# Softplus and variance operands in a PSUM bank of their own, seven banks for the rest, and new orders on all engines

### Which function is being tuned?

```python
u = _layernorm(z)                                   # over 128 channels
zxbcdt = u @ in_proj_w.T                            # z gate 256 | x 256, B 64, C 64 | dt 8
xc = silu(depthwise_conv4(xBC) + conv_b)
dt = jax.nn.softplus(dt + dt_bias)                  # 8 heads
y = _ssm_scan(x, dt, -exp(A_log), Bm, Cm) + D * x   # h = h*exp(dt*A) + dt*x (x) B ; y = h . C
yg = y * silu(z_gate)
yn = yg * rsqrt(mean(yg**2) + 1e-5) * ssm_norm_w
z = z + wn_linear(yn @ out_proj_w.T)
h = _layernorm(z)
out = z + wn_linear(gelu(wn_linear(h)))
```

### What does the change do?

Bank 7 of PSUM is taken out of the rotation and holds small operands for VectorE: `p_vb` (v again), `p_va` and `p_vs` (intermediate sums of softplus), `p_amat` (the table of A), and constants (`p_one`, `p_eps`, `p_own`). The operations of softplus and the two layer norm variances are rewritten so that one of their operands or their result lies there. Softplus is summed in another order: `rounded` makes (1+e)-1, `positive` makes max(v,0) minus it, `positive_sum` adds e, and `step_size` adds the logarithm. There are two more VectorE operations a step than before. `right_rows` becomes a scalar_tensor_tensor with `p_own`. The other seven banks are dealt out anew, the waits follow, and the bodies of TensorE, ScalarE, VectorE, GpSimd and the DMA queue have new orders.

```diff
-        UT, HT, F1 = 1, 7, 7
-        X_BANK, BC_BANK, Z_BANK = (4, 1), 6, (5, 6)
-        CB, XT_BANK, D_BANK, Y_BANK = (2, 3), (3, 0), (4, 6, 2, 0), (3, 7)
-        SS, OUT, F2, V_BANK, CS = 2, 0, 5, 2, 0
+        UT, HT, F1 = 1, 2, 3
+        X_BANK, BC_BANK, Z_BANK = (4, 2), 3, (0, 4)
+        CB, XT_BANK, D_BANK, Y_BANK = (2, 6), (1, 5), (0, 4, 5, 0), (2, 5)
+        SS, OUT, F2, V_BANK, CS = 0, 3, 6, 0, 1
...
+        p_vb, p_va, p_vs, p_amat, p_one = (ps[:, 7, n * HD:(n + 1) * HD] for n in range(5))
+        p_eps, p_own = ps[:, 7, 6 * HD:6 * HD + 4], ps[:, 7, 7 * HD:7 * HD + 1]
...
             def variance_in(x):
-                dve.tensor_scalar(ve1[:, :], mv1[:, :, 1], EPS1, None, ALU.add).then_inc(ve1_d, 1)
+                dve.tensor_tensor(ve1[:, :], mv1[:, :, 1], p_eps, ALU.add).then_inc(ve1_d, 1)
             def variance_mid(x):
-                dve.tensor_scalar(ve2[:, :], mv2[:, :, 1], EPS1, None, ALU.add).then_inc(ve2_d, 1)
+                dve.tensor_tensor(ve2[:, :], mv2[:, :, 1], p_eps, ALU.add).then_inc(ve2_d, 1)
             def add_bias(x):
-                dve.tensor_tensor(four(vb[:, :]), four(p_v), dtb[:, :].unsqueeze(1).to_broadcast([P, 4, HEADS]), ALU.add).then_inc(v_d, 1)
+                for v in (vb[:, :], p_vb):
+                    ins = dve.tensor_tensor(four(v), four(p_v), dtb[:, :].unsqueeze(1).to_broadcast([P, 4, HEADS]), ALU.add)
+                ins.then_inc(v_d, 1)
             def one_more(x):
-                dve.tensor_scalar(vu[:, :], ve[:, :], 1.0, None, ALU.add).then_inc(vu_d, 1)
+                dve.tensor_tensor(vu[:, :], ve[:, :], p_one, ALU.add).then_inc(vu_d, 1)
-            def rounding(x):
-                dve.scalar_tensor_tensor(out=vr[:, :], in0=vu[:, :], scalar=-1.0, in1=ve[:, :],
-                                         op0=ALU.add, op1=ALU.subtract).then_inc(vr_d, 1)
+            def rounded(x):
+                dve.scalar_tensor_tensor(out=vw[:, :], in0=ve[:, :], scalar=1.0, in1=p_one,
+                                         op0=ALU.add, op1=ALU.subtract).then_inc(vw_d, 1)
             def positive(x):
-                dve.scalar_tensor_tensor(out=vx[:, :], in0=vb[:, :], scalar=0.0, in1=vl[:, :],
-                                         op0=ALU.max, op1=ALU.add).then_inc(vx_d, 1)
+                dve.scalar_tensor_tensor(out=p_va, in0=p_vb, scalar=0.0, in1=vw[:, :],
+                                         op0=ALU.max, op1=ALU.subtract).then_inc(va_d, 1)
+            def positive_sum(x):
+                dve.tensor_tensor(p_vs, p_va, ve[:, :], ALU.add).then_inc(vs_d, 1)
             def step_size(x):
-                dve.tensor_tensor(dt[:, x.s, :], vx[:, :], vr[:, :], ALU.subtract).then_inc(dt_d, 1)
+                dve.tensor_tensor(dt[:, x.s, :], p_vs, vl[:, :], ALU.add).then_inc(dt_d, 1)
             def right_rows(x):
-                dve.tensor_scalar(qr[:, :], q[:, :].bitcast(FP), own[:, 1:2], own[:, 0:1], ALU.mult, ALU.add).then_inc(qr_d, 1)
+                dve.scalar_tensor_tensor(out=qr[:, :], in0=q[:, :].bitcast(FP), scalar=own[:, 1:2],
+                                         in1=p_own.to_broadcast([P, P]), op0=ALU.mult, op1=ALU.add).then_inc(qr_d, 1)
...
             def decays(x, turn):
                 if turn == 1:
+                    held(pe.wait_ge, conv_d[0], x.n * 2 + 4, 2 * QUADS)
+                    pe.wait_ge(e_a[0], x.n + 1)
+                    pe.wait_ge(e_a[2], x.n + 1)
...
```

More of the change, by code:

```diff
@@ L819, in sequence_block @@
         sq, sqs = sb("sq", [P, 2, 2, 2, P]), sb("sqs", [P, 4, P])
-        vb, vabs, ve, vu, vr, vl, vx = (sb(n, [P, HD]) for n in ("vb", "vabs", "ve", "vu", "vr", "vl", "vx"))
-        dt, dta, amat = sb("dt", [P, 2, HD]), sb("dta", [P, 2, P]), sb("amat", [P, HD])
+        vb, vabs, ve, vu, vw, vl = (sb(n, [P, HD]) for n in ("vb", "vabs", "ve", "vu", "vw", "vl"))
+        dt, dta = sb("dt", [P, 2, HD]), sb("dta", [P, 2, P])
         hi4, q, qr = sb("hi4", [P, P], FR), sb("q", [P, P], FR), sb("qr", [P, P])
@@ L856, in sequence_block @@
             sems("tap_a", 3), sems("tap1_a", 3), sems("xs_a", 2), sems("zs_a", 2), sems("e_a", 4), sems("sq_a", 2))
-        st1_d, mv1_d, ve1_d, v_d, vu_d, vr_d, vx_d, dt_d, dta_d, hi4_d, q_d, qr_d = (
-            sem(n) for n in ("st1_d", "mv1_d", "ve1_d", "v_d", "vu_d", "vr_d", "vx_d", "dt_d", "dta_d", "hi4_d", "q_d", "qr_d"))
+        st1_d, mv1_d, ve1_d, v_d, vu_d, vw_d, va_d, vs_d, dt_d, dta_d, hi4_d, q_d, qr_d = (
+            sem(n) for n in ("st1_d", "mv1_d", "ve1_d", "v_d", "vu_d", "vw_d", "va_d", "vs_d", "dt_d", "dta_d",
+                             "hi4_d", "q_d", "qr_d"))
         rsv_d, z2_d, st2_d, mv2_d, ve2_d, fin_d = (
@@ L921, in body @@
                     store(f)
+                if c:
+                    load(zres, c, zresb_p, zres_in)
             pipeline(sp, QUADS, body)
@@ L1016, in body @@
             def body(at):
-                a, b, c, d, e = at(0), at(1), at(2), at(3), at(4)
+                b, c, d, e, f = at(1), at(2), at(3), at(4), at(5)
+                if e:
+                    add_squares(e, 1)
+                if d:
+                    left(d)
+                if e:
+                    add_squares(e, 0)
                 if d:
                     right(d)
+                if f:
+                    add_fc2b(f)
                 if e:
[L1021 to L1024, removed]
+                    add_ffb(e)
+                    root_y(e)
                 if c:
+                    add_tap(c, 2)
+                if b:
+                    root_in(b)
+                    center_u(b)
+                if e:
+                    center_h(e)
+                if b:
+                    scale_u(b)
+                if c:
+                    add_tap(c, 1)
                     add_tap(c, 0)
                 if e:
[L1028 to L1042, removed]
                     root_mid(e)
@@ L1062, in turn_u @@
             def turn_u(x):
[L1063 to L1067, removed]
+                at_ends(pe.wait_ge, dtx_d[0], x.n - 1, QUADS)
+                at_ends(pe.wait_ge, e_a[0], x.n - 1, QUADS)
+                at_ends(pe.wait_ge, e_a[3], x.n - 1, QUADS)
+                at_ends(pe.wait_ge, q_d, x.n - 1, QUADS)
                 at_ends(pe.wait_ge, ut_a, x.n, QUADS)
@@ L1129, in cross @@
                 pe.wait_ge(e_a[2], x.n + 1)
+                held(pe.wait_ge, ht_a, x.n - 1, QUADS)
+                at_ends(pe.wait_ge, conv_d[1], x.n * 2 + 4, 2 * QUADS)
+                at_ends(pe.wait_ge, gate_d[0], x.n, QUADS)
+                at_ends(pe.wait_ge, ht_a, x.n - 2, QUADS)
+                at_ends(pe.wait_ge, m_d[0], x.n, QUADS)
+                at_ends(pe.wait_ge, m_d[1], x.n, QUADS)
+                at_ends(pe.wait_ge, tap1_a[1], x.n + 2, QUADS)
+                at_ends(pe.wait_ge, tap_a[1], x.n + 2, QUADS)
                 pe.wait_ge(bc_a, x.n + 1)
@@ L1231, in project_out @@
             def project_out(x):
-                at_ends(pe.wait_ge, dtx_d[1], x.n + 2, QUADS)
-                at_ends(pe.wait_ge, e_a[3], x.n + 1, QUADS)
-                at_ends(pe.wait_ge, q_d, x.n + 2, QUADS)
+                held(pe.wait_ge, conv_d[2], x.n * 2 + 6, 2 * QUADS)
+                held(pe.wait_ge, tap1_a[2], x.n + 3, QUADS)
+                held(pe.wait_ge, tap_a[2], x.n + 3, QUADS)
+                at_ends(pe.wait_ge, conv_d[2], x.n * 2 + 4, 2 * QUADS)
+                at_ends(pe.wait_ge, gl_a, x.n - 1, QUADS)
+                at_ends(pe.wait_ge, tap1_a[2], x.n + 2, QUADS)
+                at_ends(pe.wait_ge, tap_a[2], x.n + 2, QUADS)
+                at_ends(pe.wait_ge, z2_d, x.n, QUADS)
                 for pair in range(2):
@@ L1243, in turn_h @@
             def turn_h(x):
[L1244 to L1247, removed]
+                held(pe.wait_ge, conv_d[1], x.n * 2 + 8, 2 * QUADS)
+                held(pe.wait_ge, tap1_a[1], x.n + 4, QUADS)
+                held(pe.wait_ge, tap_a[1], x.n + 4, QUADS)
+                at_ends(pe.wait_ge, conv_d[1], x.n * 2 + 6, 2 * QUADS)
+                at_ends(pe.wait_ge, gate_d[0], x.n + 2, QUADS)
                 at_ends(pe.wait_ge, ht_a, x.n, QUADS)
+                at_ends(pe.wait_ge, m_d[0], x.n + 2, QUADS)
+                at_ends(pe.wait_ge, m_d[1], x.n + 2, QUADS)
+                at_ends(pe.wait_ge, tap1_a[1], x.n + 3, QUADS)
+                at_ends(pe.wait_ge, tap_a[1], x.n + 3, QUADS)
                 pe.wait_ge(hn_p, x.n + 1)
@@ L1254, in ffn1 @@
             def ffn1(x):
-                at_ends(pe.wait_ge, ht_a, x.n + 1, QUADS)
+                held(pe.wait_ge, z2_d, x.n + 2, QUADS)
+                at_ends(pe.wait_ge, conv_d[2], x.n * 2 + 8, 2 * QUADS)
+                at_ends(pe.wait_ge, gl_a, x.n, QUADS)
+                at_ends(pe.wait_ge, tap1_a[2], x.n + 4, QUADS)
+                at_ends(pe.wait_ge, tap_a[2], x.n + 4, QUADS)
+                at_ends(pe.wait_ge, z2_d, x.n + 1, QUADS)
                 pe.wait_ge(ht_a, x.n + 1)
@@ L1270, in body @@
```

(158 more changed lines are left out.)

187 lines of the change are left out of this document (78 added, 109 removed).

### What does the profiler show before the change?

One profiled execution on the slowest core, in us unless ns is written; L12 is line 12 of the kernel. 1 busy time (PEld: TensorE's weight loads), 2 busy tenths in 40 slices (PEclk: granted clock), 3 DMA queues, 4 the chain that ended last, 5 costly groups with the idle time before them and its releaser, 6 DMA issues. The chain is left out here.

```text
span 4241.4 us, 95736 instructions
## 1 busy us (share of the span) xinstructions
PE 3784.6 (89%) x31687; PEld 2670.8 (63%) x31687; DVE 3655.2 (86%) x9220; ACT 3104.0 (73%) x4884; POOL 2680.8 (63%) x2585
## 2 busy tenths in 40 slices
PE   7898989898889956999999999999999999999997
PEld 4687578658857853655665566655656555655564
DVE  4877678677857856999999999999999999999997
ACT  4445545554554547888888888888888888888886
POOL 0046006403610565888888888888888888888885
PEclk9999999999999987999999999999999999999999
DMA  2024002301310221111111111111111111111110
GB/s 92 12 63 162 6 14 93 134 1 51 118 71 12 73 82 40 46 43 48 45 45 43 48 47 43 43 48 47 43 46 46 47 43 48 44 46 43 48 44 28
DMA packets 235489, 222.81 MB, mean 53 GB/s; under 512 B 18480, under 2 KB 169776, under 8 KB 235312
## 3 DMA queue, kind: packets, MB, share of 16 engines
q1 hardware_dynamic: 235312, 220.49, 16.5%
HBM read 136.54 MB, written 67.11 MB: 48 GB/s over the span
## 5 line engine op out<-in xcount | busy, mean ns | idle before, releaser
L1406 ACT ACTIVATE g_emat<-g_ps 128x1024 f32<-128x1024 f32 x512 | 494.2, 1018 | 175.8 <-PE g_ps L1198 175.4
L1530 DVE SCALAR_TENSOR_TENSOR g_acc<-g_ps,g_conv_w,g_acc 128x504 f32<-128x504 f32 (+1 forms) x768 | 543.1, 735 | 86.6 <-ACT g_acc L1338 71.3
L1612 DVE TENSOR_TENSOR g_mmat<-g_emat,g_ps 128x1024 f32<-128x1024 f32 x512 | 599.7, 1213 | 1.1 <-PE g_ps L1135 1.0
L949 POOL TENSOR_TENSOR g_acc<-g_acc,g_tap 128x508 f32<-128x508 f32 x384 | 489.0, 1274 | 18.9 <-DVE g_acc L1530 18.9
L668 POOL MEMSET f_s_hi<- 128x192 f32 x4 | 1.0, 258 | 661.1 <-PE f_ps L355 661.1
L237 PE MATMUL f_ps<-f_s_hi,f_wf_hi 128*128 128x256 f32 x1152 | 360.3, 313 | 4.9 <-DVE f_s_lo L500 4.9
L1216 PE MATMUL g_ps<-g_mmat,g_dtx 128*32 128x128 f32 x8192 | 277.6, 276 | 64.0 <-issue 54.8
L944 POOL TENSOR_TENSOR g_sqs<-g_sq 128x256 f32<-128x256 f32 x256 | 185.6, 725 | 227.2 <-ACT g_sq L1415 227.2
L435 ACT ACTIVATE f_s_hi<-f_ps 128x384 fp32r<-128x384 f32 x256 | 125.6, 491 | 275.4 <-PE f_ps L225 270.5
L238 PE MATMUL f_ps<-f_s_lo,f_wf_hi 128*128 128x256 f32 x1152 | 326.2, 283 | 0.0
L1216 PEld LDWEIGHTS g_ps<-g_mmat,g_dtx 128*32 128x32 f32 x8192 | 212.4, 109 | 180.7 <-DVE g_mmat L1612 91.0
(11 more groups left out here) (194 smaller groups left out, 12302.3 us busy)
## 6 DMA issues: line engine op xcount, KB each, us to landing
f_xt<-in_x_cols SPq DMA_DIRECT2D x32, 1024.0 KB, 10.6
f_xres<-in_x SPq DMA_DIRECT2D x128, 256.0 KB, 2.7
z<-f_zout SPq DMA_DIRECT2D x128, 256.0 KB, 2.0
g_zin<-z SPq DMA_DIRECT2D x128, 256.0 KB, 2.7
g_zres<-z SPq DMA_DIRECT2D x128, 256.0 KB, 2.8
out<-g_outb SPq DMA_DIRECT2D x128, 256.0 KB, 2.1
g_cb<-g_bc SPq DMA_DIRECT2D x256, 64.0 KB, 2.0
f_wf_raw<-in_w_f SPq DMA_DIRECT2D x1, 576.0 KB, 6.8
```

The costliest lines, as they stand in the source:

```text
L949: pool.tensor_tensor(acc[:, j, :, 1:], acc[:, j, :, 1:], tap1[:, j, :, 0:P - 1], ALU.add).then_inc(add_p[j], 1)
L1406: act.activation(emat[:, g, :].rearrange("p (b n) -> p b n", b=2), ps[:, D_BANK[g]:D_BANK[g] + 2, :], ACT.Exp).then_inc(e_a[g], 1)
L1530: dve.scalar_tensor_tensor(out=acc[:, j, :, k:], in0=four(ps[:, bank, :])[:, :, 0:P - k], scalar=conv_w[:, j, 3 - k:4 - k], in1=acc[:, j, ...
L1612: dve.tensor_tensor(mmat[:, g, :].rearrange("p (h n) -> p h n", h=HEADS), emat[:, g, :].rearrange("p (h n) -> p h n", h=HEADS), scores[g]. ...
```

### How long did it take before?

| | |
|---|---|
| median of the runs | 4256.1 us |
| time of the profiled execution | 4243.18 us |
| its span | 4241.4 us |
| TensorE busy | 3784.6 us, 89% |
| VectorE busy | 3655.2 us, 86% |
| ScalarE busy | 3104.0 us, 73% |
| GpSimd busy | 2680.8 us, 63% |

### What was expected?

The prediction took VectorE to bound the sequence loop, 19.6 of about 20.2 us a pass; of 1.17 us net off VectorE, 0.85 x 128 = 109 us would be saved, giving 4147 us, range 4085 to 4245.

### Did it help?

Change in run time: -2.5%.

The kernel after takes 4148.07 us (median of four runs, 4144.51 to 4155.24), the kernel before 4256.0 us. The ratio is 0.975, with a 95% interval of 0.9737 to 0.9762: 108 us less, or 0.84 us in each of 128 passes. The profiled execution took 4155.24 us.

What follows compares the result with a forecast made beforehand.

Steps and rivals of the forecast that it cites:

- Operations on SBUF wait for GpSimd: VectorE's 1+e, variance and rounding term (925, 556, 536 ns) wait GpSimd out; an operand in PSUM would end that wait.
- 1.17 us of VectorE a pass: Sequence loop: 2.02 us leave VectorE, some 0.52 come back, two added operations cost 0.18 and 0.15; net 150 us.
- VectorE bounds the kernel: Sequence loop: VectorE is busy 971.5 of 1000 us, 19.6 us a pass, idle 0.6, and bounds the kernel.
- TensorE's 18.9 us is the floor: Sequence loop: VectorE's work falls to 18.4 us, below TensorE's 18.9, so not all of the saving reaches the end.
- Saves 0.85 of it, near 19.3 us a pass: Sequence loop: TensorE and VectorE trade places near 19.3 us a pass; 0.85 x 128 = 109 us saved.
- The way to the slower side: Seven banks: TensorE waits, turn 1 of decays for the last convolution tap; 1 us longer a pass gives 4385 us; slower 0.16.

### Why was the prediction right, and where its reasons were not?

The forecast was 4147 us and the time is 4148; the sum came out, through an account of which only parts held.

**"Operations on SBUF wait for GpSimd": right.** Before, the addition 1+e on a 128x32 tile took 925 ns and ended 0.04 us after a GpSimd operation; with an operand in PSUM it takes 179. With three such operands added to the old orders, the wait jumped to the next operation with two SBUF inputs (179 to 976 ns), again ending with GpSimd's. The Trainium skill, "SBUF — State Buffer", section "Who interferes with whom", says that a VectorE operation with two SBUF inputs contends with a GpSimd operation that reads SBUF, that `tensor_scalar` can do so in its two-port modes, and that there the one that issues first keeps the port and the other fully blocks; the 976 ns (two SBUF inputs) and the 925 ns (`tensor_scalar`) agree with it. In which mode that `tensor_scalar` ran, no run here shows.

**"1.17 us of VectorE a pass": near in size, wrong in whose doing.** By means, 1+e (925 to 179 ns), the first variance (556 to 150) and the rounding term (536 to 176) less the added sum (180) and the second addition of the bias (189), with small changes in the others, make 1.1 us; by shares the busy time fell by 0.93 us, from 19.58 to 18.65. But in the new orders with all operands back in SBUF and in their old forms, 1+e took 175 ns and the variance 163. The wait belongs to the moment at which such an operation runs, not to the operation alone. What the PSUM bank spares in those orders are two others, the last sum of softplus (582 to 183) and `right_rows` (716 to 315).

**"VectorE bounds the kernel", and "TensorE's 18.9 us is the floor": both wrong as sums of busy time.** In the old orders with the cheaper operations, VectorE lost 0.5 us of busy time a pass by one move, which would be 59 us, and 3 us were gained (4241.5 to 4238.3). With 0.20 us of VectorE work added to the kernel after it took 4146.4, and with one more product on TensorE 4152.0. TensorE's busy time itself fell to 18.4 us without a product less: a busy share next to 94% was no floor. What was right in it: before, a long piece of VectorE's list, 1+e in it, lies on the chain that closes the pass.

**The main cause.** The new orders gave most of it: with every operand in SBUF and in its old form they alone took 4175.2 us, 78 us less than the kernel before, and the PSUM bank adds 27. They replaced one chain that closes the pass by a shorter one. Before, it went from ScalarE's taps through VectorE's list, delayed by GpSimd at 1+e, to TensorE's mix and x projection and back to the taps, 20.15 us. ScalarE idled on its way: 1.33 us a pass for the decays, 0.36 for 1+e, 0.53 for the x projection. This much is read from the timeline, and no run moved a piece of it alone, so which of the new places broke the old chain stays open. After, it is a loop through three engines: ScalarE's last squares, GpSimd's sum and rows for the decays, TensorE's first turn of decays, output projection, transpose and second turn of decays, ScalarE's last exps (8.93 us up to there), and ScalarE's list back to the squares (10.39 us), 19.32 us in all. 0.83 x 128 = 106 of the 108 us. That this loop sets the pass is shown by one small ScalarE operation put into the kernel after: inside it 4170.7 us, outside it 4148.4. The PSUM operand let `right_rows`, which GpSimd's rows need, end before GpSimd comes to need it: 0.21 us less on the loop, 27 us, and 27 were measured.

**"Saves 0.85 of it, near 19.3 us a pass": right by luck of two errors.** The 19.3 was a guess between VectorE's 18.4 and the pass before, justified by TensorE's busy time. The pass is 19.32 us for another reason. The output projection between the two turns of decays, which the prediction counted as a help to the bank hand-offs, lies on the loop, 1.8 us of it; what the pass would be with it elsewhere, no run shows.

**The way to the slower side** was that seven banks make TensorE wait, above all turn 1 of decays for the last convolution tap. It didn't happen: giving one purpose its eighth bank back changed 4175.2 to 4169.5 us, inside the intervals. But the named hand-off is real, and only about 0.2 us behind the loop: when the squares were put ahead of a table load, to cut the loop, the time stayed (4144.0 us), and turn 1 started 0.06 us behind the last tap.

### What carries over to other kernels?

Where several engines show 90% or more, look for the chain that closes on itself in one pass. Check that no operation on it waits for work outside it; that its pieces add up to the pass proves nothing. Then put one small operation inside it and the same outside. An operation delayed by GpSimd tells of its moment: move it into GpSimd's own waits, or give it a PSUM operand, and look at which operation inherits the wait. Where a second chain is only 0.2 us shorter than the first, as here, cutting the first can give no more than that, and an edit that lengthens the second gives nothing.

### What did the runs show of the hardware that was not expected?

- Small VectorE operations with no dependence follow each other faster than they last: the repeated 128x128 product of 0.28 us delayed its successor by 0.20, and the 128x32 addition of 0.19 us by 0.11.
- Even a 128x4 addition is held up by GpSimd: 556 ns on average before, 150 after, with an operand in PSUM.
- The order of a rewrite can matter more than its operands: the same `tensor_scalar` of 128x32 in SBUF took 925 ns in one order and 175 in another.
